# Query and key projections as split products, expert weights fetched late in eight pieces, a final stage with 2 KB rows and a ring of five

## The edit

The query and key weights are split too, and from step 3 on each of their products is three float32r products with 108 moving columns; they now wait for the low part from GpSimd. Their unsplit weights move to the second weight buffer, so the first two experts are fetched in steps 20 to 24, as eight DMAs of 672 KB. In a step, `project_v(1)` comes ahead of `values(0)`. In the final stage the two rows that a partition takes lie side by side in memory (2 KB instead of two pieces of 1 KB), in loads and stores, and the ring of row buffers has 5 places instead of 3.

```diff
-WORK_COLS = 20992
+WORK_COLS = 16768
-YRING = 3
+YRING = 5
+PIECES = 4
+PIECE = EXPERT_COLS // PIECES
+WEIGHT_PIECES = {}
+for i, at in enumerate((0, 1, 2, 2, 3, 3, 4, 4)):
+    WEIGHT_PIECES.setdefault(LOOP_END + at, []).append((i // PIECES, i % PIECES))
...
-        wqk = [early(KT, 512), early(KT, 384)]
-        to_split = [(tokw, tokw_parts)] + [(w[l], p[l]) for l in range(2) for w, p in ((wv, wv_parts), (wo, wo_parts))]
+        wqk = [raw[1][:, 0:KT * 512].rearrange("p (t d) -> p t d", d=512),
+               raw[1][:, KT * 512:KT * 896].rearrange("p (t d) -> p t d", d=384)]
+        wqk_parts = [parts(f"wqk{l}", KT, (512, 384)[l]) for l in range(2)]
+        to_split = [(tokw, tokw_parts)] + [(w[l], p[l]) for l in range(2) for w, p in ((wv, wv_parts), (wo, wo_parts), (wqk, wqk_parts))]
...
-                if step == 3:
+                if step == LOOP_END:
                     pool.wait_ge(AB[0]["v"], 3)
+                    pool.wait_ge(AB[0]["qk"], 3)
+                    pool.wait_ge(AB[1]["qk"], 1)
...
-                    for e in range(RAW):
-                        pool.dma_start(raw[e][:], expert_w[:, e]).then_inc(expert_loaded[e], 16)
+                for e, piece in WEIGHT_PIECES.get(step, ()):
+                    col = slice(piece * PIECE, (piece + 1) * PIECE)
+                    pool.dma_start(raw[e][:, col], expert_w[:, e, col]).then_inc(expert_loaded[e], 16)
...
-                pe.wait_ge(AB[l]["xt"], 2 * n)
+                if early:
+                    pe.wait_ge(AB[l]["xt"], 2 * n)
+                else:
+                    pe.wait_ge(xt_low[l], n)
                 for j in range(4 - l):
                     for t in range(KT):
-                        last = T.matmul(qk_bank[:, j * ROWS:(j + 1) * ROWS], wqk[l][:, t, j * 128:(j + 1) * 128], xt[l][:, t, 0:ROWS],
-                                        start=t == 0, stop=t == KT - 1)
+                        to, at = qk_bank[:, j * ROWS:(j + 1) * ROWS], slice(j * 128, (j + 1) * 128)
+                        if early:
+                            last = T.matmul(to, wqk[l][:, t, at], xt[l][:, t, 0:ROWS], start=t == 0, stop=t == KT - 1)
+                        else:
+                            last = split_product(to, [w[:, t, at] for w in wqk_parts[l]], [x[:, t] for x in xt_parts[l]],
+                                                 t == 0, t == KT - 1)
...
+                if live(step, 2):
+                    project_v(1, Lb[2], s - 1, early)
                 if live(step, 1):
                     if past(s):
                         pe.wait_ge(AB[0]["z"], s)
                     values(0, Y, s)
-                if live(step, 2):
-                    project_v(1, Lb[2], s - 1, early)
...
                 pool.wait_ge(high_part, 1)
+                for i in range(2):
+                    pool.wait_ge(res_stored[i], 8 * GROUPS)
...
-                pool.dma_start(sums, residual[0:TOKENS, :].rearrange("(g r) d -> r g d", r=TILE)).then_inc(base_loaded, 16)
+                pool.dma_start(sums.rearrange("p (b g) d -> p b g d", g=2),
+                               residual[0:TOKENS, :].rearrange("(b r g) d -> r b g d", r=TILE, g=2)).then_inc(base_loaded, 16)
...
-                        pool.dma_start(yrow[:, b % YRING, k], yk[r0:r0 + 2 * TILE, :].rearrange("(g r) d -> r g d", r=TILE))\
-                            .then_inc(y_in[b % YRING], 16)
+                        pool.dma_start(yrow[:, b % YRING, k], yk[r0:r0 + 2 * TILE, :].rearrange("(r g) d -> r g d", r=TILE))\
+                            .then_inc(rows_in[b], 16)
```

More of the change, by code:

```diff
@@ L57 @@
 LOOP_END = GROUPS - 2
+PIECES = 4
[3 more added lines that the diff above has]
+    WEIGHT_PIECES.setdefault(LOOP_END + at, []).append((i // PIECES, i % PIECES))
+assert PIECE * PIECES == EXPERT_COLS
 def program(nc, patches, tok_w, tok_b, pos, a_wqk, a_wv, a_wo, b_wqk, b_wv, b_wo, ln1, ln2, router,
@@ L140, in program @@
         dw_loaded = [sem(f"dw_loaded{i}") for i in range(2)]
-        y_in = [sem(f"y_in{i}") for i in range(YRING)]
+        y_in = [sem(f"y_in{i}") for i in range(3)]
         spare_zeroed, base_loaded, rows_ready = (sem(n) for n in ("spare_zeroed", "base_loaded", "rows_ready"))
@@ L774, in transpose_x, with project @@
                 last.then_inc(done, 1)
-            def project(l, qk_bank, n):
-                pe.wait_ge(AB[l]["xt"], 2 * n)
+            def project(l, qk_bank, n, early):
+                if early:
+                    pe.wait_ge(AB[l]["xt"], 2 * n)
+                else:
+                    pe.wait_ge(xt_low[l], n)
                 for j in range(4 - l):
                     for t in range(KT):
-                        last = T.matmul(qk_bank[:, j * ROWS:(j + 1) * ROWS], wqk[l][:, t, j * 128:(j + 1) * 128], xt[l][:, t, 0:ROWS],
-                                        start=t == 0, stop=t == KT - 1)
+                        to, at = qk_bank[:, j * ROWS:(j + 1) * ROWS], slice(j * 128, (j + 1) * 128)
[4 more added lines that the diff above has]
+                                                 t == 0, t == KT - 1)
                 last.then_inc(AB[l]["qk"], 1)
@@ L879, in body @@
                 if live(step, 0):
-                    project(0, Lb[3], s + 1)
+                    project(0, Lb[3], s + 1, early)
                 if live(step, 2):
@@ L895, in body @@
                         pe.wait_ge(rr_ready, s - 3)
-                    project(1, Lb[1], s - 1)
+                    project(1, Lb[1], s - 1, early)
+                if live(step, 2):
+                    project_v(1, Lb[2], s - 1, early)
                 if live(step, 1):
@@ L970, in program @@
         assert BATCHES * 2 == OUT_TILES
+        rows_in = y_in + y_placed + y_fetched[0:2]
+        rows_in_first = [0] * 3 + [16 * ((TILES - 1 - i) // 4 + 1) for i in range(4)] + [16 * ((TILES - 1 - i) // 4 + (i < (TILES - 1) % 4)) for i in range(2)]
         yrow = raw[1][:, 0:YRING * 4 * DIM].rearrange("p (i k g d) -> p i k g d", i=YRING, k=2, d=DIM)
@@ L1034, in _ @@
                     sp.wait_ge(out_ready, 2 * b + 2)
-                    sp.dma_start(out[b * 2 * TILE:(b + 1) * 2 * TILE, :].rearrange("(g r) d -> r g d", r=TILE),
+                    sp.dma_start(out[b * 2 * TILE:(b + 1) * 2 * TILE, :].rearrange("(r g) d -> r g d", r=TILE),
                                  sums[:, 2 * b:2 * b + 2]).then_inc(out_stored, 16)
@@ L1052, in split @@
                     h, l = (x[:, e % RING * EXPERT_COLS:(e % RING + 1) * EXPERT_COLS] for x in (high, low_))
-                    pool.wait_ge(expert_loaded[e % RAW], 16 * (e // RAW + 1))
+                    pool.wait_ge(expert_loaded[e % RAW], 16 * (e // RAW + PIECES))
                     if e >= RING:
@@ L1122, in _ @@
                 attention_act(act)
-                act.wait_ge(expert_loaded[0], 16)
+                act.wait_ge(expert_loaded[0], 16 * PIECES)
                 A.activation(high[:, 0:FIRST_COLS], raw[0][:, 0:FIRST_COLS], ACT.Copy).then_inc(first_high, 1)
@@ L1357, in _ @@
                         base(b)
-                    pe.wait_ge(y_in[b % YRING], 32 * (b // YRING + 1))
+                    pe.wait_ge(rows_in[b], rows_in_first[b] + 32)
                     for k in range(2):
```

## What the kernel has to compute

```python
h = patches(x) @ W + b + pos                       # 64 images, 36 patches of 768, DIM 256
h = layernorm(h + attention_a(h))                  # 16 heads of 16, window mask; q, k, v, o projections
# block b: rmsnorm, causal attention with rope, 8 key heads, then a mixture of experts
x = h + attention_b(rmsnorm(h) * ln1) @ wo
g = rmsnorm(x) * ln2
w = top2_of_8(softmax(g @ router))                 # normalised weights
moe = sum_e w[e] * ((silu(g @ gate[e]) * (g @ up[e])) @ down[e])   # 896 hidden columns
out = layernorm(h + x + moe)                       # float32, 2304 rows of 256
```

## Where the time went without the edit

| what | value |
|---|---|
| median of 3 runs | 921.56 us (919.68 to 923.61) |
| the profiled execution, its own time | 921.3 us |
| its span in the profile | 919.5 us |
| PE busy | 833.7 us (91%) |
| POOL busy | 535.9 us (58%) |
| DVE busy | 526.0 us (57%) |
| ACT busy | 352.6 us (38%) |
| mean granted TensorE clock | 0.962 |

### Its profile

The page is one execution under the profiler, slowest core; times in us unless marked ns, Lnnn a source line. Parts: engine busy times, 40 slices in busy tenths (PEclk is TensorE's granted clock), DMA queues, the critical chain, the costliest instruction groups (busy, mean ns, idle before and its releaser), DMA issues.

```text
span 919.5 us, 20633 instructions
## 1 busy us (share of the span) xinstructions
PE 833.7 (91%) x6131; PEld 752.0 (82%) x6132; DVE 526.0 (57%) x1435; ACT 352.6 (38%) x942; POOL 535.9 (58%) x504
## 2 busy tenths in 40 slices
PE   5778799999999999999873699999999999999975
PEld 4567699999999999999763599999999999999931
DVE  1455476677776777767854454555555455545426
ACT  1434355656556565665544121112111211121115
POOL 2444366656666657666553997462845568782252
PEclk9999799999999999999975799999999999999999
DMA  6213422222222222212112444414141145442136
GB/s 207 55 37 136 184 66 74 71 68 65 66 78 64 72 65 66 79 45 69 54 49 85 155 156 148 148 34 154 28 149 34 33 147 154 145 148 66 56 113 214
DMA packets 61941, 88.22 MB, mean 96 GB/s; under 512 B 19381, under 2 KB 51690, under 8 KB 60884
## 3 DMA queue, kind: packets, MB, share of 16 engines
q1 hardware_dynamic: 49056, 41.26, 15.9%
q0 software_dynamic: 10352, 45.02, 14.2%
q10 hardware_dynamic: 2500, 1.52, 0.6%
HBM read 51.27 MB, written 22.80 MB: 81 GB/s over the span
## 4 chain that ended last, share of the span: by engine, by line
PE 72%; issue 8%; POOL 7%; SPq 5%; DMA 4%; DVE 2%; ACT 1%; ACTq 0%; POOLq 0%; DVEq 0%
PE L L781 6%; SPq L294 5%; PE X L1279 5%; PE X L1280 4%; PE X L1281 4%; PE L L1281 4%; PE L L1280 4%; PE L L1279 4%; PE L L1303 4%; PE Y L806 3%; PE Y L1280 3%; PE Y L1279 3%; PE Y L1281 3%; PE X L806 3%; PE L L758 3%
## 5 line engine op out<-in xcount | busy, mean ns | idle before, releaser
L1209 DVE CAST act_high<-L 128x512 fp32r<-128x512 f32 x86 | 53.7, 624 | 168.2 <-PE L L1303 168.2
L1056 POOL TENSOR_TENSOR w_high<-raw,nil 128x5376 fp32r<-128x5376 f32 x7 | 64.0, 9147 | 77.8 <-PE L L1281 77.8
L357 POOL TENSOR_TENSOR ot_low<-work,ot_high 128x216 fp32r<-128x216 f32 x44 | 24.9, 566 | 128.5 <-ACT ot_high L486 128.5
L1279 PE MATMUL L<-w_high,act_high 128*128 x301 | 92.0, 306 | 0.0
L346 POOL TENSOR_TENSOR work<-work 108x768 f32<-108x768 f32 x44 | 69.2, 1573 | 36.3 <-DMA work<-work 36.2
L1281 PE MATMUL L<-w_high,act_low 128*128 x301 | 85.3, 283 | 0.0
L1280 PE MATMUL L<-w_low,act_high 128*128 x301 | 85.1, 283 | 0.0
L781 PE MATMUL L<-work 128*128 128x108 f32 x616 | 80.2, 283 | 4.3 <-ACT xt_high L456 3.0
L1058 POOL TENSOR_TENSOR w_low<-raw,w_high 128x5376 fp32r<-128x5376 f32 x7 | 82.7, 11819 | 0.5
L781 PEld LDWEIGHTS L<-work 128*128 128x128 f32 x616 | 74.5, 197 | 8.3 <-ACT xt_high L456 6.0
L1130 ACT ACTIVATE sg<-Y 128x384 f32<-128x384 f32 x43 | 21.1, 491 | 148.4 <-PE Y L1281 148.4
(11 more groups left out here) (229 smaller groups left out, 2385.2 us busy)
## 6 DMA issues: line engine op xcount, KB each, us to landing
raw<-in_expert_w POOLq DMA_DIRECT2D x8, 2688.0 KB, 9.2
work<-work SPq DMA_DIRECT2D x396, 36.0 KB
work<-in_patches SPq DMA_DIRECT2D x22, 324.0 KB, 3.1
xa<-expert_rows_in SPq DMA_DIRECT2D x43, 128.0 KB, 2.1
yt<-expert_rows_out POOLq DMA_DIRECT2D x42, 128.0 KB, 2.4
raw<-token_rows_out POOLq DMA_DIRECT2D x18, 256.0 KB, 4.4
expert_rows_out<-rr SPq DMA_DIRECT2D x22, 128.0 KB
expert_rows_out<-hc SPq DMA_DIRECT2D x21, 128.0 KB, 1.7
```

What stands on the lines that cost most here:

```text
L1056: P.tensor_tensor(h, raw[e % RAW][:], nil[:].to_broadcast([128, EXPERT_COLS]), ALU.add).then_inc(high_part, 1)
L1209: V.tensor_copy(high, src).then_inc(high_done, 1)
L1279: T.matmul(ps, x[0], w_high, start=start, stop=False)
```

## Timing with the edit

The edit cost 11.3% of the run time.

| what | before | after |
|---|---|---|
| median | 921.54 us | 1026.83 us (4 runs, 1017.08 to 1031.6) |
| ratio, 95% interval | | 1.1128 (1.1044 to 1.1213) |
| span of the profiled execution | 919.5 us | 1025.0 us |
| PE busy | 833.7 us | 919.9 us |
| mean granted clock | 0.962 | 0.898 |

The kernel became 11% slower; the forecast was 928 us with a range to 962.

The account below looks back on a forecast made before the run. TensorE was taken to set the pace in the steady attention steps, with the new wait the largest cost. The sum was 921.6 + 25 + 4 - 10 - 11 + 3 + 2 - 6 = 928.6 us; forecast 928 us, range 904 to 962.

Parts of the forecast that it names:

- TensorE sets the pace, and each wait lengthens the step: Steady attention steps, 120 to 420 us: TensorE 98% busy, steps about 19.3 us; any wait or extra work lengthens them directly.
- The first projection waits 1.3 us a step behind GpSimd's expansion, the second 0.2 us; together 29 us: Query/key projections waiting for GpSimd's low part: 1.3 us in 19 steps, about 25 us; second projection perhaps 4 us.
- 42 products cost 0.07 us each, 10 us saved: Projections: 28 float32 instructions, about 3.5 us, become 42 products, 3.0 us; saves 0.5 us a step, 10 us.
- The clock stays full: Steady attention steps: TensorE taken as 98% busy at full clock from 120 to 420 us; no slower-clock cost in the sum.
- Moving the weights' fetch gives 11 us back: Step 3: the fetch of both experts holds up small copies for 10.88 us; moving it gives back about 11 us.
- the late pieces cost 3: Draining steps, which wait on small copies and GpSimd: the pieces cost some of the fetch's gain again, 3 us.
- splitting two more weights 2: Start of the kernel: splitting two more weights costs 2 us.
- The final stage is 6 us shorter: Final stage: a ring of five and longer rows hide two refill waits; adds of 2 us a batch remain; 6 us saved.
- the wait might shrink to 0.3 us as the steps shift: Faster rival: GpSimd reaches the low part earlier, stall about 0.3 us, 29 falls to 8, about 908 us; faster overall: 0.34.
- The rival on the slow side: Projections: if 108 float32r columns stream no faster than float32's passes, products add 35 us or more; slower overall: 0.50.

## Review

### Why the prediction was wrong

The main cause: the change took the query and key projections from 28 float32 instructions to 42 float32r products that wait for GpSimd, and that alone cost 116 us; the rest of the change saved 11. The instructions of either kind start 0.11 us apart, so the products cost more by their number. With the projections put back to float32 the kernel took 910.6 us, against 921.5 before and 1026.8 with the whole change. Of the 116 us, the wait alone makes 46.8 (957.5 us with float32 projections that wait), the products alone 34.3 (944.9 us with split products that don't wait), and 35.1 come only from both together. Some 30 of these are TensorE's clock in 14 steady steps, which took 343.2 us, where steps at full clock took 22.3 us each.

- **TensorE sets the pace, and each wait lengthens the step.** Right. A wait of 1.2 and one of 0.2 us, with nothing else changed in the projections, took the steady step from 19.2 to 21.1 us; with the whole change it went from 19.3 to 24.5.
- **The first projection waits 1.3 us a step behind GpSimd's expansion, the second 0.2 us; together 29 us.** The mechanism and the size in a steady step were right: 1.21 us in the trace, and 1.22 and 0.22 with the wait alone. The total was short: alone it cost 46.8 us, 25.5 in 14 steady steps and some 20 in the filling and draining steps, which hold five of the 19 first projections and seven of the 21 second ones. The forecast took 19 steps, all alike.
- **42 products cost 0.07 us each, 10 us saved.** This is the first step that failed. The 0.07 us is a fourth of one piece of the chain of before, 0.29 us, with four float32 instructions that move eight columns. In the timeline those four take 0.46 us, and the loads of their weights 0.64 us, of which 0.27 lie ahead of the first of them, behind earlier work. So the piece of the chain was too short for their price:

```profile
243.55 0.64 PEld L923 LDWEIGHTS L<-work 128*108 128x108 f32 x4
...
243.82 0.46 PE L923 MATMUL L<-work 128*108 128x8 f32 x4
```

  At full clock 42 split products took 4.75 us up to the start of what follows, and 28 float32 instructions 3.14 (the forecast's 3.5 counts the last of each group to its own end). That is 0.11 us for one of either kind, and half more instructions. The forecast had the wrong sign: +1.5 us a step, not -0.5. With 54 columns instead of 108 a product still took 0.11 us, so the price is not that of the columns. That it is the loading of the weights was not isolated; the loads start at the same distance as the products. The Trainium skill, "TensorE: Matmul & The Clock Gate", section "LDWEIGHTS (loading the stationary operand)", has the time of a load go by the columns of the weights, divided by 1.2 in ns: 107 ns for 128 columns. The 0.111 us measured here at full clock is near it; at half the clock the loads and products started 0.21 us apart.
- **The clock stays full.** The forecast has no term for a slower clock; it took the 98% busy at full clock of before as lasting. This is the second step that failed. With the whole change the granted clock between 120 and 420 us was 0.88, and a step was 24.5 us on average, while its steps at full clock were 22.3 to 22.4. Neither the wait alone (steady clock 1.00) nor the split products alone (1.00) did this, so this loss needed both. Filling the wait with ten useless products brought the clock back to 1.00 behind the first step and took 32 us off. With the low part made ahead of GpSimd's expansion, and not behind it, the wait was 0.62 us in place of 1.21, the clock 0.97, and the kernel 47 us faster. An idle stretch is not always needed: with split products of 54 columns and no wait the clock was 0.92, and the one run took 34 us more than with 108 columns. What in the products the clock goes by stays open. The Trainium skill, "TensorE: Matmul & The Clock Gate", section "What's actually happening", says that the gate is set by how busy the engine has recently been. The falls behind a wait, and the clock that came back when the wait was filled, agree with it; with 54 columns PE showed 4.00 us busy of 4.00 in the window ahead of the fall, so there the busy time of the profile did not tell it.
- **Moving the weights' fetch gives 11 us back, the late pieces cost 3, splitting two more weights 2.** The first was right: 10.5 us, measured with the float32 projections. The drain cost 7.9 us instead of 3, measured with the float32 projections; of this 5.6 us are two small copies that took 4.29 and 5.37 us in place of 2.03 and 2.04. Splitting the two weights cost 5.6 us instead of 2: with split products that don't wait, the third value expansion of GpSimd starts at 67.1 us, against 61.5 with float32 ones.
- **The final stage is 6 us shorter.** Right, and for the reason given. From the landing of the last rows in memory to the end it was 35.5 us before and 29.8 with the whole change (29.6 with the float32 projections). Before, the chain of work that ended last waited for three batches of rows, 3.56, 3.46 and 4.57 us; now it waits for one, 3.06 us. The ring and the longer rows were not taken apart.
- **The sum.** It came out 98 us too low. The products and the splitting of their weights are 42 of these (34.3 us in place of -8), the loss that only both causes together bring 35, the wait 18 (46.8 for 29), and the drain 5; the other terms take back 2.
- **The rivals.** That the wait might shrink to 0.3 us as the steps shift did not happen: it was 1.21 us. The rival on the slow side, that 108 float32r columns stream no faster than float32's passes (35 us or more for the products), named the right size, 34.3 us, though the run with half the columns shows that the streaming is not the reason; and 5.6 of the 34.3 are the splitting of the weights. That its size fits is luck. The range ended at 962, with no room for the clock.

### What to carry to other kernels

Before small float32 products are split in three, the floor of one product should be taken from a long row of products with the same weights' width, from one start to the next, and not from a piece of the chain: with 128-column weights a split product took 0.11 us whether it moved 108 or 54 columns, and so did a float32 instruction, so three of the one (0.34 us) cost more than two of the other (0.22 us). A new wait for another engine should be priced twice where TensorE is the bottleneck, once as idle time and once for the clock, and read together with what follows it. The clock row of the page is to be read for each stage, as the clock can fall while the engine is shown as fully busy. A bundle should be taken apart before it is judged: here the other parts were worth 10 us together and were hidden by the split of the projections.

### What the runs showed of the hardware

- The granted clock fell with TensorE shown as never idle: 1.00, 0.85 and 0.50 in three successive windows of 4 us, each with 4.00 us busy, with products of 54 columns.
- Ten more products in a step, ahead of the split ones and of which nothing was used, made the kernel 32 us faster (1026.8 to 994.5 us), as the clock rose from 0.88 to 0.98.
- A product of 128-column weights in float32r started every 0.111 us with 108 columns and with 54, and a float32 instruction with 128-column weights and 108 columns every 0.11 us; in float32r with 256 columns and 108-column weights it was 0.12 us.
- The costs of the wait and of the split products did not add up: 46.8 us and 34.3 us apart, 116.2 together.
